# Splitting constant work at the start and moving expert-weight spreads at the end of a fused attention and expert kernel

### Which function is being tuned?

```python
def xattn(x, ctx):                      # x: layer-normalised input, 16 heads of 8 channels
    y  = softmax(mask_causal(q k^T / sqrt(8))) v        # self attention, 256 x 256 per head
    y += softmax(qc kc^T / sqrt(8)) vc                  # cross attention, keys and values from ctx
    return merge_heads(y) @ Wp + bp

def experts(x):                         # 16 experts, 64 hidden units each
    combine = route(x)                  # sigmoid scores, best 2 of 4 groups, best 4 experts
    return sum(combine[:, e] * ((silu(x @ w_gate[e].T) * (x @ w_up[e].T)) @ w_down[e].T) for e in range(16))

x = x + tanh(g_xattn) * xattn(layernorm(x), ctx)
x = x + tanh(g_ffn) * experts(layernorm(x))
```

### What does the change do?

Nothing is computed differently; words are moved between engines and in their order. The tanh of the two gates becomes a word (`gt`) instead of ScalarE's first instruction. The making of the masks on GpSimd becomes two words with the first normalisation's reciprocal root between them, and all six mask copies become words of VectorE. Batch 0's self stacks go through DRAM as those of later batches do. In batch 7 the gates go to the two banks of the `exp` chunks instead of the shared one, one spread stays a matmul, three become a store and six broadcasting loads of 128 KB each, and the last weighting moves from GpSimd to VectorE. All orders are changed; their first and last lines are shown.

```diff
-        y:7 y:7:1 up:6 ga:6:1 yT:7 up:6:1 wp:7 ga:6:2 up:6:2 ga:6:3 up:6:3 xn2T:7 logits:7 down:6 down:6:1 down:6:2 up:7
-        down:6:3 down:6:4 down:6:5 down:6:6 down:6:7 ga:7 combT:7 ga:7:1 sprd:7 up:7:1 ga:7:2 sprd:7:1 up:7:2 ga:7:3
-        sprd:7:2 sprd:7:3 up:7:3 down:7 down:7:1 down:7:2 down:7:3 down:7:4 down:7:5 down:7:6 down:7:7''',
...
+        combT:6 down:5:7 y:7 ga:6 up:6 y:7:1 ga:6:1 yT:7 up:6:1 wp:7 ga:6:2 up:6:2 ga:6:3 up:6:3 xn2T:7 logits:7 ga:7
+        down:6 ga:7:1 down:6:1 down:6:2 down:6:3 up:7 down:6:4 down:6:5 down:6:6 combT:7 down:6:7 sprd:7 ga:7:2 up:7:1
+        ga:7:3 up:7:2 down:7 down:7:1 up:7:3 down:7:2 down:7:3 down:7:4 down:7:5 down:7:6 down:7:7''',
...
-        xnT_e:0 q32:0 proj_e:0 fk:0 v_e:0 fk:0:1 xnT_e:1 proj_e:0:1 hk:0:8 hk:0:9 fk:0:2 fk:0:3 proj_e:1 v_e:1 hk:0:10
...
-        tanh:6:1 yT_e:7 tanh:6:2 tanh:6:3 xn2T_e:7 rt:7 tanh:7 combT_e:7 tanh:7:1 tanh:7:2 sprd_e:7 tanh:7:3 sprd_e:7:1
-        sprd_e:7:2 sprd_e:7:3''',
+        xnT_e:0 proj_e:0 q32:0 fk:0 v_e:0 xnT_e:1 proj_e:0:1 fk:0:1 hk:0:8 proj_e:1 hk:0:9 part0:1 v_e:1 hk:0:10 hk:0:11
...
+        combT_e:7 tanh:7 sprd_e:7 tanh:7:1 tanh:7:2 tanh:7:3''',
     'dve': '''
-        heads:0 stats1:0 xnv:0 stats1:1 scale:0 tri:0 tri:0:1 hk:0 hk:0:1 hk:0:2 sp1:0 hk:0:3 hk:0:4 hk:0:5 hk:0:6
...
+        stats1:0 heads:0 xnv:0 scale:0 stats1:1 tri:0 tri:0:1 sp1:0 hk:0 hk:0:1 hk:0:2 hk:0:3 sp3:0 hk:0:4 hk:0:5
...
+        tup:7 swish:7:1 out:6 tup:7:1 swish:7:2 tup:7:2 swish:7:3 tup:7:3 fhcv:7:3 out:7''',
     'pool': '''
-        masks:0 rstd1:0 rstd1:1 rows:0 xn1:1 rstd1:2 xn1:2 vclear:0 vclear:0:1 vx:0 vx:1 sp1:1:1 sp3:1:1 rstd1:3 xn1:3
...
+        masks:0 rstd1:0 masks:0:1 rows:0 rstd1:1 xn1:1 rstd1:2 vclear:0 xn1:2 sp1:1:1 sp3:1:1 rstd1:3 xn1:3 vx:0
...
-        load:0 load:1 xr:0 w:0 load:2 load:3 xr:1 vo:0 fq:0 fq:0:1 fq:0:2 load:4 vi:0 vo:1 pd0:1 ones:0 fq:0:3 fq:0:4
...
+        load:0 w:0 load:1 load:2 xr:0 xr:1 fq:0 fq:0:1 vo:0 fq:0:2 pd1:0:1 load:3 pd0:0:1 pd0:1 vi:0 pd2:0:1 ones:0
...
+        xr:6 vi:7 kst:7:1 shd:6:1 cout:4 qst:7:1 cin:4 st:3 shd:7 st:4 cout:5 xr:7 shd:7:1 cin:5 cout:6 cin:6 st:5
+        cout:7 cin:7:1 cin:7:2 cin:7:3 st:6 st:7''',
...
+
+        def gates_in(b, j):
+            return gate_bank if b < B - 1 else exp_bank[j % 2]
...
+            if b == 0 and kind == CROSS:
                 for n in range(PARTS):
-                    eng.wait_ge(part_out[kind][n], stores_of_part(0))
-            elif b > 0:
-                loads, uses = STACK_DMAS[kind], b // SLOTS + (b % SLOTS > 0)
-                without_zeros = kind == SELF and b % SLOTS > 0
-                eng.wait_ge(stack_in[b % SLOTS][kind], 16 * (loads * uses - without_zeros))
+                    eng.wait_ge(part_out[kind][n], stores_of_part(0, kind))
+            elif b >= 0:
+                copied = kind == CROSS and b % SLOTS == 0
+                without_zeros = kind == SELF
+                eng.wait_ge(stack_in[b % SLOTS][kind], 16 * (STACK_DMAS[kind] * (b // SLOTS + 1 - copied) - without_zeros))
...
-        def copy_first(eng, qk, kind, n):
+        def copy_first(eng, qk, n):
+            kind = CROSS
 
             eng.wait_ge(split[kind], n + 1)
-            if kind == SELF:
-                eng.wait_ge(masks_in[0], 2)
             src = part[:, kind, n, qk * T:(qk + 1) * T]
...
+            def spread_last(j):
+                b = B - 1
+                sp.wait_ge(comb_stored, 16 * b + 16)
+                sp.wait_ge(f_hc_done, GP * b)
+                for e2 in range(2):
+                    src = c_scr.rearrange("(j e) t -> e j t", e=2)[e2][2 * j:2 * j + 2].partition_broadcast(I)
+                    sp.dma_start(comb[e2 * I:(e2 + 1) * I, 2 * j:2 * j + 2, :], src).then_inc(last_comb_in[j], 16)
 
...
-            def make_masks():
+            def make_masks(step):
                 first = 64
+                at_q, at_k = (a[first:128, 128:].rearrange("p (r c) -> p r c", c=ROW_TOKENS) for a in (tri_q, tri_k))
+                if step == 0:
+                    start_masks(at_q, at_k)
+                else:
+                    cut_masks(at_q, at_k, SHIFT_ROW + 1 - first, first)
+
+            def start_masks(at_q, at_k):
                 pool.wait_ge(const_made, 1)
-                at_q, at_k = (a[first:128, 128:].rearrange("p (r c) -> p r c", c=ROW_TOKENS) for a in (tri_q, tri_k))
                 for c in range(ROW_TOKENS):
                     nc.gpsimd.memset(at_q[:, :, c:c + 1], -AT[c]).then_inc(const_step, 1)
                     nc.gpsimd.memset(at_k[:, :, c:c + 1], FROM[c]).then_inc(const_step, 1)
                 pool.wait_ge(const_step, 2 + 2 * ROW_TOKENS)
-                row = SHIFT_ROW + 1 - first
+
+            def cut_masks(at_q, at_k, row, first):
...
+                if b == B - 1 and j == 0:
+                    pool.wait_ge(spread_done, 1)
+                elif b == B - 1:
+                    pool.wait_ge(last_comb_in[j], 32)
                 elif j == 0:
                     pool.wait_ge(comb_in, b * 32 + 32)
...
-            act.wait_ge(w_rows, 16)
-            nc.scalar.activation(gate[:, 0:2], gates, ACT.Tanh).then_inc(gate_made, 1)
+            def gate_values():
+                act.wait_ge(w_rows, 16)
+                nc.scalar.activation(gate[:, 0:2], gates, ACT.Tanh).then_inc(gate_made, 1)
 
...
-            def copy_masks(qk, s):
-                act.wait_ge(tri_made, 2)
-                st, tri = ((q_stack, tri_q), (k_stack, tri_k))[qk]
-                nc.scalar.activation(st[64:128, s, SELF], tri[64:128, 0:T].unsqueeze(1).broadcast_to([64, H, T]),
-                                     ACT.Copy).then_inc(masks_in[s], 1)
-
...
-
-            def spread_out(b, j):
-                act.wait_ge(spread_ready, j + 1)
-                if j == 0:
-                    ge(act, f_hc_done, GP * b)
-                nc.scalar.activation(comb[:, 2 * j:2 * j + 2, :], spread_bank[j][:, :].rearrange("p (n x) -> p n x", n=2),
-                                     ACT.Copy).then_inc(spread_done, 1)
+                nc.scalar.activation(f_tanh[:, :], gates_in(b, j)[:, :], ACT.Tanh, scale=0.5).then_inc(f_tanh_done, 1)
+
+            def spread_out(b):
+                act.wait_ge(spread_ready, 1)
+                ge(act, f_hc_done, GP * b)
+                nc.scalar.activation(comb[:, 0:2, :], max_bank[0][:, :].rearrange("p (n x) -> p n x", n=2), ACT.Copy).then_inc(spread_done, 1)
...
-                    ge(pe, out_made, b)
+                    if b < B - 1:
+                        ge(pe, out_made, b)
+                    else:
+                        pe.wait_ge(exp_done, B * NC2)
                     if b == 0:
                         pe.wait_ge(proj_free[CROSS], EARLY - 1)
-                ge(pe, f_gate_done, b * GP + j)
-                hidden(b, j, gate_bank, w_gate).then_inc(gates_ready, 1)
+                ge(pe, f_gate_done, b * GP + j - (b == B - 1))
+                hidden(b, j, gates_in(b, j), w_gate).then_inc(gates_ready, 1)
 
             def ups_of(b, j):
+                if j == 0:
+                    misc_evacuated(pe, "xn2T", b)
                 if b == 0 and j == 0:
+                    pe.wait_ge(w_experts, 32)
                     pe.wait_ge(proj_free[SELF], EARLY - 1)
                 ge(pe, ups_free, b * GP + j)
                 hidden(b, j, up_bank, w_up).then_inc(ups_ready, 1)
 
             def down(b, j):
-                if j == 0:
+                if j == 0 and b < B - 1:
                     pe.wait_ge(f_gate_done, b * GP + GP)
-                pe.wait_ge(f_hc_done, b * GP + j // 2 + 1)
+                elif j == 0:
+                    pe.wait_ge(out_made, b)
+                if b < B - 1 or j // 2 < GP - 1:
+                    pe.wait_ge(f_hc_done, b * GP + j // 2 + 1)
+                else:
+                    pe.wait_ge(last_weighed, 1)
                 for n in range(NQ):
                     last = pe.matmul(gate_bank[:, n * 128:(n + 1) * 128], f_h[:, j, n * 128:(n + 1) * 128], w_down[:, j, :],
                                      start=j == 0 and n == 0, stop=j == NB - 1 and n == NQ - 1)
                 if j == NB - 1:
                     last.then_inc(down_done, 1)
 
-            def spread_weights(b, j):
-
-                if j == 0:
-                    misc_evacuated(pe, "combT", b)
-                    pe.wait_ge(expert_step, 2)
-                    pe.wait_ge(max_taken, B * NC1)
-                    pe.wait_ge(exp_done, B * NC2)
+            def spread_weights(b):
+
+                misc_evacuated(pe, "combT", b)
+                pe.wait_ge(expert_step, 2)
+                pe.wait_ge(max_taken, B * NC1)
                 for n in range(2):
-                    last = pe.matmul(spread_bank[j][:, n * T:(n + 1) * T], expert_of[:, (2 * j + n) * 128:(2 * j + n + 1) * 128], combT[0:E, :],
+                    last = pe.matmul(max_bank[0][:, n * T:(n + 1) * T], expert_of[:, n * 128:(n + 1) * 128], combT[0:E, :],
                                      start=True, stop=True)
...
```

(112 more changed lines are left out.)

214 lines of the change are left out of this document (65 added, 149 removed).

### Where does the old version spend its time?

The page is one execution under the profiler, slowest core; times in us unless marked ns, Lnnn a source line. Parts: engine busy times, 40 slices in busy tenths (PEclk is TensorE's granted clock), DMA queues, the critical chain, the costliest instruction groups (busy, mean ns, idle before and its releaser), DMA issues.

```text
span 341.4 us, 8799 instructions
## 1 busy us (share of the span) xinstructions
PE 313.7 (92%) x3194; PEld 247.3 (72%) x3194; DVE 256.6 (75%) x656; ACT 207.8 (61%) x403; POOL 155.1 (45%) x190
## 2 busy tenths in 40 slices
PE   0799778999999997999999999999999999989796
PEld 0567546777687786878887878888968787777665
DVE  4778476667879896998888988888688764567842
ACT  1349898877787673566556865754756657642131
POOL 6561469862520838004713693666400650712514
PEclk9999999999999999999999999999999999999999
DMA  4266576687747387339616875486712501506000
GB/s 129 59 165 175 153 186 158 168 213 247 200 121 172 105 168 191 104 76 212 166 35 123 167 189 144 106 168 162 198 39 58 100 2 47 100 3 138 17 0 15
DMA packets 38328, 42.51 MB, mean 124 GB/s; under 512 B 4110, under 2 KB 33838, under 8 KB 36142
## 3 DMA queue, kind: packets, MB, share of 16 engines
q1 hardware_dynamic: 35838, 40.78, 48.7%
q10 hardware_dynamic: 2448, 1.18, 1.4%
HBM read 30.63 MB, written 8.77 MB: 115 GB/s over the span
## 4 chain that ended last, share of the span: by engine, by line
PE 63%; DMA 12%; issue 7%; SPq 5%; DVE 4%; POOL 3%; ACT 3%; ACTq 1%; POOLq 0%; DVEq 0%
PE bank L1037 12%; PE bank L955 11%; PE bank L1062 7%; PE bank L934 6%; PE bank L911 5%; PE bank L931 5%; DMA q_stack<-q_scr 4%; PE bank L908 4%; DMA q_stack<-shiftT 3%; PE bank L890 3%; DMA comb<-c_scr 3%; DVE row_max L1142 2%; PE bank L961 1%; PE bank L970 1%; PE bank L1009 1%
## 5 line engine op out<-in xcount | busy, mean ns | idle before, releaser
L1142 DVE TENSOR_REDUCE row_max<-bank 128x2 f32<-128x512 f32 (+1 forms) x224 | 147.0, 686 | 42.1 <-PE bank L908 20.1
L799 ACT ACTIVATE probs<-bank 128x512 f32<-128x512 f32 x224 | 126.4, 596 | 57.9 <-PE bank L934 31.5
L1037 PE MATMUL bank<-xn2T,w_pairs_sb 128*128 128x256 f32 x256 | 66.7, 387 | 1.7 <-DVE f_gate L1222 0.9
L955 PE MATMUL bank<-probs,v_ext 128*32 128x256 f32 (+1 forms) x1024 | 55.1, 355 | 0.4 <-ACT probs L799 0.4
L695 POOL TENSOR_TENSOR f_h<-f_h,comb 128x512 f32<-128x512 f32 x32 | 40.1, 1269 | 27.1 <-DMA comb<-c_scr 14.7
L1037 PEld LDWEIGHTS bank<-xn2T,w_pairs_sb 128*128 128x128 f32 x256 | 44.0, 190 | 7.9 <-issue 2.2
L934 PE MATMUL bank<-q_stack,k_stack 73*128 73x256 bf16 x256 | 44.2, 273 | 2.8 <-issue 1.7
L955 PEld LDWEIGHTS bank<-probs,v_ext 128*32 128x32 f32 x1024 | 29.3, 109 | 19.4 <-issue 3.0
L911 PE MATMUL bank<-k_stack,q_stack 72*128 72x256 bf16 x224 | 39.6, 273 | 2.3 <-DMA q_stack<-q_scr 1.3
L908 PE MATMUL bank<-k_stack,q_stack 121*128 121x128 bf16 (+1 forms) x384 | 34.8, 219 | 1.7 <-DVE row_max L1142 1.1
L1062 PE MATMUL bank<-w_down,f_h 128*128 128x128 f32 x256 | 35.0, 278 | 0.4 <-POOL f_h L695 0.4
(11 more groups left out here) (136 smaller groups left out, 405.5 us busy)
## 6 DMA issues: line engine op xcount, KB each, us to landing
k_stack<-k_scr SPq DMA_DIRECT2D x42, 192.0 KB
q_stack<-q_scr SPq DMA_DIRECT2D x14, 576.0 KB
comb<-c_scr SPq DMA_DIRECT2D x14, 512.0 KB, 6.9
q_scr<-part SPq DMA_DIRECT2D x42, 64.0 KB
k_scr<-part SPq DMA_DIRECT2D x42, 64.0 KB
v_scr<-v_out SPq DMA_DIRECT2D x8, 256.0 KB, 3.1
v_back<-v_scr SPq DMA_DIRECT2D x8, 256.0 KB, 4.2
k_stack<-part ACTq DMA_DIRECT2D x18, 64.0 KB
```

The source lines that it names most:

```text
L799: nc.scalar.activation(probs[:, seq % NP, :], exp_bank[s % 2][:, :], ACT.Exp).then_inc(exp_done, 1)
L955: last = pe.matmul(pv_bank[32 * n:32 * n + VW, col + q0:col + T], v[:, VW // 2 * odd:VW // 2 * odd + VW], weights, start=odd == 0 and kt = ...
L1037: last = pe.matmul(bank_of[:, n * T:(n + 1) * T], w[:, e0:e0 + 128], xn2T[:, :], start=True, stop=True)
L1142: nc.vector.tensor_reduce(row_max[:, kind, h0:h0 + nh, qt], max_bank[k % 2][:, :].rearrange("p (h k) -> p h k", h=nh), AX.X, ALU.max).then ...
```

### What were the times without the change?

| what | value |
|---|---|
| time, median of three | 344.49 us |
| profiled execution, its time | 343.2 us |
| profiled execution, span | 341.4 us |
| TensorE matmuls busy | 313.7 us (92%) |
| VectorE busy | 256.6 us (75%) |
| ScalarE busy | 207.8 us (61%) |
| GpSimd busy | 155.1 us (45%) |
| mask copy, 64 x 4096 bfloat16, ScalarE (4 in all) | 3.6 us each |
| the same copy on VectorE (2 in all) | 1.22 us each |
| issue of one 64 KB copy of batch 0's parts by ScalarE's queue | some 0.6 us |
| spread of routing weights by transfer, 512 KB, issue to landing | 6.9 us median |

### What happened to the run time?

Faster: a run takes 3.4% less time than it did.

The changed kernel took 334.42 us (median of four, 332.79 to 336.05) against 346.21 us for the kernel before beside it: ratio 0.9659, 95% interval 0.9561 to 0.9757, so 3.4% or about 11.8 us faster. Beside the later runs the kernel before took 345.24, 344.87 and 344.10 us, so the gain may lie nearer 10 us. The profile before is of an execution of 343.2 us at a mean clock of 1.000, which is quicker than all four beside the changed kernel, so the two profiles show only 7.1 us of the difference. Two other executions of the changed kernel ran at 0.994 and 0.995 and took 332.79 and 333.04 us.

What follows compares the result with a forecast made beforehand. TensorE was taken as busy nearly all the time from 60 to 300 us, so gains lay only where it starves: 3 + 4 + 2 = 9 us, less about 1.5, gives 344.5 - 7.5 = 337.0 us, range 331.0 to 343.0.

Steps and rivals of the forecast that it cites:

- The start: Before the first projection: masks split, tanh later, weights first bring it from 10.18 to near 7 us, about 3 us gained.
- The first batch: Between 30 and 60 us: relieving ScalarE of mask copies and transfer issues gains 4 of TensorE's 5.7 us idle.
- The end: Last expert layer: three spreads leave TensorE, final add starts near 336.7 instead of 338.75 us, 2 us gained.
- The steady part: Reordered steady stretch, together with VectorE's extra copies: about 1.5 us lost.

### Why was the prediction right in its sum and wrong in several of its terms?

The measured outcome is 3.4% faster, 334.42 against a forecast of 337.0 us and inside its range. The main cause is that the moved words and the new order of the engines' lists pay only together. The moves are three: at the start, the masks split, the tanh later and the weights loaded first; in the first batch, the mask copies on VectorE and batch 0's self stacks through DRAM; at the end, two banks for the gates, three spreads by transfers and the last weighting on VectorE. All three with the lists otherwise in the old order gave 1.1% (343.10 us, ratio 0.9889, 0.9811 to 0.9967), the new order with the code of the kernel before cost 2.4% (351.17 us, ratio 1.0236, 1.0156 to 1.0316), and together they gave 3.4% (ratio 0.9659, 0.9561 to 0.9757). In the old order the end alone gave 3.9 us, the start alone 2.0, and the first batch alone cost 3.0 in the better of two placements; that makes 2.9 us, near the 3.8 us that all three gave in one kernel. The step from there to 3.4%, some 8 us of 345, came with the new order. From 30 to 60 us TensorE stood idle for 7.4 us with the moves in the old order and for 3.9 us in the changed kernel, with a mean granted clock of 0.83 against 1.00.

- **The start, forecast at 3 us.** The mechanism was right: the first projection came at 7.29 instead of 10.18 us. The size was off: with this move alone the projection came at 8.40 us, because VectorE's old list scales the weights behind the second batch's statistics, and the kernel took 342.41 against 345.24 us, 2.0 us less by the ratio. In the profiled execution of the changed kernel the lead didn't last: TensorE waited 2.73 us for the second batch's normalisation and then ran at half clock until 21 us. The forecast had no term for the clock.
- **The first batch, forecast at 4 us, as a term that can be added.** This step failed. That ScalarE was overloaded is right, its busy time between 30 and 60 us fell by 10.5 us; but the moves alone made the kernel slower in both placements tried, 354.16 and 347.79 against 345.24 and 344.87 us. In the first, a 4 KB row of shifts, which the first exponentials need, took 6.8 us to land behind 1.1 MB of stack loads, and TensorE stood still for 7.71 us. In the second, TensorE waited 4.1 us for a normalisation on GpSimd. Within the new order the moves are needed: without them the kernel took 346.17 us beside 344.10 us for the kernel before, of which one wait of 6.95 us belongs to the place in which the mask copies were put back.
- **The end, forecast at 2 us.** That the spreads leave the path was right and the size was too small: alone it gave 3.9 us. The forecast had the last broadcast set the end, 10.3 us after the transposed weights, an estimate from the 6.9 us of the full-size broadcasts. The 128 KB ones landed in 3.0 us (median), and the last weighting never waited for them. So TensorE's saving of about 3 us of spread matmuls could come through in full.
- **The steady part, forecast to lose 1.5 us.** Wrong in sign, by TensorE's idle time. VectorE's load rose (46.7 of 50 us between 100 and 150 us), but TensorE's idle time there fell from 2.06 to 0.27 us. It was 0.3 to 0.6 us in all four kernels with the new order and 0.8 to 2.5 us in all seven with the old one, the kernel before among them. In the profiles the new order saves the wait for GpSimd's normalisation, which no longer stands behind weightings that wait for a broadcast.

The terms' errors cancelled: the order, taken as a loss, was a gain beside the moves, and the first batch, taken as a gain by itself, wasn't one. That the sum came within 2.6 us is partly luck.

What stays open: how the 8 us divide between order and first batch, since every mixed kernel needed a placement of its own and each placement brought waits of its own. In the kernel with the new order alone, one wait of 6.95 us behind two mask copies on ScalarE is nearly the whole loss of 7.1 us between its median and that of the kernel before, so by itself the order is about level (an estimate). With the moves in the old order, GpSimd waited 12.82 us for the second batch's values, against 5.12 us in the kernel before. Open too are about 2 us of TensorE's busy time. With the gap at 12 us filled with unused transposes and a clock of 1.00 it was 310.0 us, 1.5 of them the transposes, so 308.5 against 313.7 us before; the three removed spreads account for 3 of the 5.2.

### What carries over to other kernels?

Where every engine works through a fixed list, a word that is moved must be timed together with the words behind it: price the wait that the move creates in its new queue, not only the time that it frees. Small urgent transfers are issued ahead of large ones in the same queue. A lead at the start is worth only what the next wait on any engine leaves of it, and a gap that it opens on TensorE can cost the clock as well.

### What did the runs show of the hardware?

In the changed kernel TensorE's granted clock fell to 0.50, which is 1.2 of 2.4 GHz, near 14.1 us, while TensorE was idle from 11.8 to 14.5 us, and rose again near 21 us. With 1.47 us of unused transposes in that gap it stayed at 1.00. It fell once more near 321 us, after a stretch with gaps of at most 0.87 us between its matmuls; with the end alone changed, it kept 1.00 after gaps of at most 0.88 us there. The Trainium skill, page "TensorE: Matmul & The Clock Gate", section "Part 1: The HAM clock gate", says that the gate's ratio is only ever half or full; the trace agrees, with 0.50 and 1.00 and only mixed means between. If TensorE's work is what counts, a mean clock of 0.985 over 334.3 us means 5.0 us lost, of 0.994 over 331.0 us 2.0 us (estimates), and the two executions differ by 3.3 us.

At the very start the matmuls are slow though the row of the clock reads 1.00: in the kernel before, two projections of 128x256 in float32 took 1.19 us at 10.18 us and 0.59 us at 15.23 us. In the changed kernel two such projections took 1.06 us both at 9.13 us, with the row at 1.00, and at 17.55 us, with the row at 0.50.

A 4 KB transfer took 6.8 us behind 1.1 MB in its queue and 3.3 us behind copies of 64 KB. The Trainium skill, page "DMA: Bandwidth & Descriptors", section "Queues, rings and completion order", says that each DMA engine takes the descriptors of a queue in order; the two landings agree with that.

ScalarE took 3.6 us for the mask copy of 64 x 4096 bfloat16, VectorE 1.2 to 1.4 us.
